# An attention block of a fused four-layer kernel: its first half of the tokens is taken ahead of, and between, the down products of the feed-forward before it

## The chip, the core and the metric

The kernel runs on one core of a Trainium2 chip. A core has TensorE (PE, matrix products, with its weight loads PEld), VectorE (DVE), ScalarE (ACT), GpSimd (POOL) and SyncE (SP, which only issues transfers here); each runs its own stream of instructions in order, and they wait for each other by semaphores. The metric is the time of one execution on the device in microseconds (us).

## What is computed

A token array of 4 x 256 rows of 256 elements (1024 tokens) passes through four cross-attention layers with one context of 4 x 64 rows. The change lies at the seam of the last two. Layer 2 ends with a feed-forward, layer 3 is a 16-head attention and a second feed-forward:

```python
# layer 2, its end
h = _layer_norm(x, ln_mlp_scale, ln_mlp_offset)
h = jax.nn.gelu(h @ w_fc1 + b_fc1, approximate=False) @ w_fc2 + b_fc2
x = x + h
# layer 3
x = layer_norm(hidden_states, ln1_w, ln1_b)
q = (x @ q_w + q_b)                      # 16 heads of 16
scores = jnp.einsum('bhqd,bhkd->bhqk', q, k) * scale   # masked, softmax over 64 keys
out = jnp.einsum('bhqk,bhkd->bqhd', attn, v) @ cproj_w + cproj_b
hidden = out + residual
y = layer_norm(hidden, ln2_w, ln2_b)
return hidden + (jax.nn.gelu(y @ fc_w + fc_b, approximate=True) @ proj_w + proj_b)
```

Everything is float32; the feed-forwards split each operand in a high and a low part and add three products.

## The kernel before

The 1024 tokens are eight tiles of 128 rows, q = 0 to 7; a "half" is four of them (512 tokens). The residual stream xB stays on the chip, one tile per q. All four layers are in one program, and the order on each engine is simply the order in which the code is written for that engine. Three parts of wide PSUM (wide_ps, slots 0 to 2 of 1024 columns) and two of narrow PSUM (narrow_ps, slots 0 and 1) are handed out in turn by a ring (`take_wide`, `take_narrow`): PE waits until the user before has drained the slot. Attention scores take wide slots 0 and 1 (SCORES), transposed probabilities slot 2 (TURNS).

A feed-forward (`mlp(n, ...)`, n = 0, 1, 2; feed-forward 1 is layer 2's, 2 is layer 3's) goes for each half over four "up" tiles (12 products of 128x512 each, L518); ACT applies the gelu into scoresb, DVE splits it in two parts (hidden, L1468 and L1469), and the "down" products (48 for a pair of tiles q, L537) leave the result in narrow PSUM. The order on PE is: up tiles of half 0, up tile 0 of half 1, down of tiles 0 to 3, up tiles 1 to 3 of half 1, down of tiles 4 to 7.

On each down result DVE runs `stream_norm`: it normalises the tile before (L1420, once POOL has taken the power -1/2 of the variance, L1768), adds the residual (L1440) and takes the statistics (L1407, L1408, L1412). POOL also adds a bias row to xB for the next layer (`add_row`, L1764).

Between the two feed-forwards stands attention 3. PE turns the norms of both halves (`norm_turn(5)`, L483; ACT empties them with scale and bias, L1111), makes the queries (`queries`, L496, two tiles of 256 columns by all tokens, emptied by ACT into qT), and then runs eight units, one for each q. A unit is: scores S (PE, L937), "front" on DVE (scale and mask L1484, maximum L1488, negated maximum L1489), shift on POOL (L1781) and exponential on ACT (L1236 for four heads, L1239 for the rest), "middle" on DVE (sum L1508, reciprocal L1513), normalisation on POOL (L1792; units 6 and 7 on DVE, L1518), transposes T of the probabilities (PE, L570; ACT copies them to probsT), values (PE, L949; ACT empties them into qT), projection (PE, L561), and `stream_norm` 6 on DVE. The units are software-pipelined: scores are three steps ahead, values one behind, the projection two behind. When all eight are through, norms 6 of half 0 are turned and emptied, DVE splits them (`x_parts`, L1452 and L1454), and feed-forward 2 begins.

`idle_products` (L470) are products whose result is overwritten; they keep PE running where it would wait: among the last turned norms of (ln, 5), ahead of the first scores, of the first T and of the first up tile. The feed-forward 2 weights are loaded by SP once the last down product of feed-forward 1 is through, are cast by ACT (`mlp_high`, L233) and split by DVE (`weights_low`, L239).

## Time and profile before

| | us |
|---|---|
| median of three runs | 750.37 (742.66 to 752.0) |
| the profiled execution, its time | 744.77 |
| its span, first to last instruction | 743.0 |
| PE busy | 676.0 (91%) |
| DVE busy | 487.4 (66%) |
| ACT busy | 362.9 (49%) |
| POOL busy | 311.9 (42%) |

The span is what the trace shows; 1.8 us lie around it. Shares of busy time are means over stretches with different limits, so the rows that follow further below are read by stretch: feed-forward 1 ends near 620 us, attention 3 runs to about 690 us, and feed-forward 2 takes the rest. PE's granted clock over the whole span is 0.97 of full speed.

### The profile page before, as it was taken

What the parts mean: (1) busy time and instruction counts of PE and PEld (TensorE: products, weight loads), DVE (VectorE), ACT (ScalarE), POOL (GpSimd) and SP (SyncE); (2) the same over time, 40 slices, a digit from 0 to 9 for tenths busy, and PEclk for the clock granted to TensorE, in tenths of its full rate; (3) what the DMA queues carried; (4) which work ended last, traced back from release to release, by engine and by line L of the source; (5) the groups of instructions that cost most, each with busy time, mean ns of one, the idle gap of its engine ahead of it and who ended that gap; (6) DMA issues with size and microseconds to landing.
All of it is one profiled execution on the core that took longest, in us unless ns stands there. A gap on an engine that the chain in (4) does not pass through costs nothing.

```text
span 743.0 us, 11768 instructions
## 1 busy us (share of the span) xinstructions
PE 676.0 (91%) x4312; PEld 480.8 (65%) x4312; DVE 487.4 (66%) x848; ACT 362.9 (49%) x963; POOL 311.9 (42%) x306
## 2 busy tenths in 40 slices
PE   8789999898998887699999999999998999987898
PEld 7555556466983554567746877764776897455698
DVE  4356568757359999856555774436587774698544
ACT  2144444437344777555656535746651422585311
POOL 5034264534017999375135556004356223483100
PEclk9788999999999999999999999999999999998999
DMA  7955675000015000072420002230000003000000
GB/s 201 252 157 159 152 208 139 2 30 1 1 50 178 1 0 3 0 228 86 143 84 1 2 1 85 86 115 0 1 0 1 1 2 113 1 1 1 0 29 30
DMA packets 41010, 47.24 MB, mean 64 GB/s; under 512 B 5793, under 2 KB 35066, under 8 KB 40954
## 3 DMA queue, kind: packets, MB, share of 16 engines
q1 hardware_dynamic: 39784, 45.47, 20.9%
q10 hardware_dynamic: 1170, 1.02, 0.6%
q8 instruction: 35, 0.57, 0.3%
q14 instruction: 21, 0.17, 0.1%
HBM read 38.24 MB, written 8.13 MB: 62 GB/s over the span
## 4 chain that ended last, share of the span: by engine, by line
PE 62%; DVE 24%; ACT 5%; issue 3%; POOL 3%; DMA 2%; ACTq 0%; SPq 0%; DVEq 0%; POOLq 0%
PE narrow_ps L537 9%; PE wide_ps L518 8%; PE wide_ps L890 7%; PE narrow_ps L912 6%; PE wide_ps L832 5%; PE narrow_ps L720 5%; PE wide_ps L873 4%; DVE mx L1488 3%; DVE scoresb L1484 3%; PE wide_ps L570 3%; PE wide_ps L860 3%; DVE sums L1508 2%; PE wide_ps L656 2%; DVE mx L1570 2%; DVE region L1643 2%
## 5 line engine op out<-in xcount | busy, mean ns | idle before, releaser
L1768 POOL TENSOR_TENSOR rstd<-veps,mhalf 128x1 f32<-128x1 f32 x56 | 33.2, 594 | 163.4 <-DVE veps L1412 157.2
L1792 POOL TENSOR_TENSOR probs<-scoresb,rcp 128x1024 f32<-128x1024 f32 x36 | 70.2, 1950 | 26.9 <-DVE rcp L1513 26.8
L1111 ACT ACTIVATE probsT<-wide_ps 128x1024 f32<-128x1024 f32 x40 | 41.1, 1027 | 63.5 <-PE wide_ps L570 63.4
L537 PE MATMUL narrow_ps<-wstream_r,hidden 128*128 128x256 f32 x576 | 70.9, 284 | 0.3 <-DVE xB L1440 0.3
L537 PEld LDWEIGHTS narrow_ps<-wstream_r,hidden 128*128 128x128 f32 x576 | 70.4, 191 | 1.1 <-DVE xB L1440 0.5
L518 PE MATMUL wide_ps<-xq_r,wstream_r 128*128 128x512 f32 x192 | 63.7, 415 | 3.2 <-DVE xq_r L1452 3.2
L1570 DVE TENSOR_REDUCE mx<-wide_ps 128x2 f32<-128x640 f32 x64 | 49.5, 817 | 22.5 <-PE wide_ps L656 22.4
L570 PEld LDWEIGHTS wide_ps<-ident,probs 128*128 128x128 f32 x320 | 36.5, 143 | 42.3 <-issue 39.7
L570 PE MATMUL wide_ps<-ident,probs 128*128 128x128 f32 x320 | 43.1, 278 | 20.6 <-POOL probs L1792 16.3
L832 PE MATMUL wide_ps<-scoresb_r,probs_r 128*128 128x256 f32 x256 | 54.2, 295 | 6.5 <-DVE wstream_r L1624 4.2
L890 PE MATMUL wide_ps<-region,actT 128*128 128x512 f32 x128 | 57.3, 595 | 1.4 <-ACT scoresb L1250 1.4
L912 PE MATMUL narrow_ps<-region,probsT 128*128 128x256 f32 x256 | 57.7, 379 | 0.0
L1168 ACT ACTIVATE scoresb<-wide_ps,col 128x512 f32<-128x512 f32 x48 | 30.4, 685 | 55.0 <-PE wide_ps L518 54.7
L1764 POOL TENSOR_TENSOR xB<-xB,rows 128x256 f32<-128x256 f32 x40 | 30.3, 765 | 54.4 <-DVE rows L1695 53.8
L832 PEld LDWEIGHTS wide_ps<-scoresb_r,probs_r 128*128 128x128 f32 x256 | 41.6, 189 | 17.1 <-issue 10.5
L912 PEld LDWEIGHTS narrow_ps<-region,probsT 128*128 128x128 f32 x256 | 47.5, 190 | 5.8
L1624 DVE TENSOR_TENSOR wstream_r<-wstream,probs_r 128x256 fp32r<-128x256 f32 x64 | 30.7, 523 | 30.3 <-ACT probs_r L1323 30.3
L1781 POOL TENSOR_TENSOR scoresb<-scoresb,mx 128x768 f32<-128x768 f32 x24 | 36.8, 1535 | 26.5 <-DVE negmx L1489 26.4
L518 PEld LDWEIGHTS wide_ps<-xq_r,wstream_r 128*128 128x128 f32 x192 | 37.5, 199 | 12.9 <-DVE xq_r L1452 4.4
L1250 ACT ACTIVATE scoresb<-wide_ps,negmx 128x64 f32<-128x64 f32 x128 | 39.3, 336 | 12.6 <-DVE negmx L1499 12.5
L1440 DVE TENSOR_TENSOR xB<-narrow_ps,xB 128x256 f32<-128x256 f32 x48 | 20.1, 419 | 34.5 <-PE narrow_ps L537 23.6
L890 PEld LDWEIGHTS wide_ps<-region,actT 128*128 128x128 f32 x128 | 23.8, 190 | 28.9 <-issue 23.9
(198 smaller groups left out, 1591.0 us busy)
## 6 DMA issues: line engine op xcount, KB each, us to landing
wstream<-in_L_xattn_wk SPq DMA_DIRECT2D x8, 512.0 KB, 3.9
wstream<-in_L_xattn_wv SPq DMA_DIRECT2D x8, 512.0 KB, 5.2
wstream<-in_L_xattn_wo SPq DMA_DIRECT2D x8, 512.0 KB, 3.9
qrow<-qscratch SPq DMA_DIRECT2D x16, 192.0 KB
xq<-in_wqT SPq DMA_DIRECT2D x6, 512.0 KB, 4.9
kscratch<-kparts SPq DMA_DIRECT2D x8, 320.0 KB, 2.5
qscratch<-qparts SPq DMA_DIRECT2D x8, 256.0 KB, 3.1
wstream<-in_L_xattn_mlp_w SPq DMA_DIRECT2D x4, 512.0 KB, 4.3
```

The lines of the kernel that those rows point to most:

```text
L518: m = mm(ps[:, j * 512:(j + 1) * 512], w1[pw][:, kc, f * P:(f + 1) * P], xparts[px][:, kc, half * 512:(half + 1) * 512], start=kc == 0 and ...
L537: m = mm(ps[:, 0:D], hidden[:, ph, f, qoff((q + i) % 4)], w2[pw][:, f, :], start=f == 0 and part == 0, stop=f == NF - 1 and part == 2)
L570: m = nc.tensor.transpose(ps[:, j * P:(j + 1) * P], probs[:, u % 2, j * P:(j + 1) * P], ident[:])
L720: m = mm(ps[32 * j:32 * j + 32, o:o + S], lhs, rhs, start=k in (0, 5), stop=k in (4, 7))
L832: last = mm(ps[:, m * 256:(m + 1) * 256], w[:, m, kc, :], cparts[:, part, kc, :], start=kc == 0 and i == 0, stop=kc == NC - 1 and i == 2)
L890: m = mm(ps[:, g * 512:(g + 1) * 512], actT[:, c, qoff(q)], G[:, c, 8 * g:8 * g + 8, b * T:(b + 1) * T], start=c == 0, stop=c == NC - 1)
L912: m = mm(ps[:, 0:D], probsT[:, u % 2, r * P:(r + 1) * P], VW[:, q // 2, r, :], start=r == 0, stop=r == 7)
L1111: nc.scalar.activation(dst, src, ACT.Identity, **kw).then_inc(ring.drained[ring.slot(key)], 1)
L1250: ins = nc.scalar.activation(scoresb[:, u % 3, h * T:(h + 1) * T], wide_ps[:, wide.slot(key), h * T:(h + 1) * T], ACT.Exp, scale=SCALE2, b ...
L1570: v.tensor_reduce(mx0[:, half % 2, qh, pl:pl + 3:2], ps[:, :, 0:KEYS0], AX, ALU.max).then_inc(wide.drained[wide.slot(key)], 1)
L1781: g.tensor_tensor(s3[:, DIRECT:], s3[:, DIRECT:], mx[:, u % 3, DIRECT:].unsqueeze(2).broadcast_to([P, 16 - DIRECT, T]), ALU.subtract).then ...
L1792: g.tensor_tensor(probs[:, u % 2, :].rearrange("p (h k) -> p h k", h=16), s3, rcp[:, u % 3, :].unsqueeze(2).broadcast_to([P, 16, T]), ALU. ...
```

## The change

Attention 3 is no longer a block of its own between the feed-forwards. `mlp` gets two hooks, `early` (called after each up tile of half 1) and `rest` (called in place of the down products of tiles 4 to 7). On PE, the norms of half 0 are turned after up tile 2 of half 1, the queries of half 0 are made after up tile 3 (a new `queries_half`: four products of 128x512 in one wide slot), and a hand-written list `attend3` runs units 0 to 3 around the down products of tiles 4 to 7. Norms 5 of tiles 4 to 7, the queries of half 1 and units 4 to 7 follow; norms 6 of half 0 are turned, emptied and split in the middle of these, not at the end. The idle products among the turned norms and ahead of the first scores are gone; those ahead of the first T and of the first up tile stay. ACT, DVE and POOL have lists of their own in the same spirit. No product, transfer or vector instruction is added or taken away beside these idle products; the two query empties of 1024 columns become four of 512.

```diff
@@ pe
+            def queries_half(layer, w, half, among):
+                ps, filled = take_wide(("q", layer, half), 2, among)
+                for c in range(NC):
+                    for kc in range(NC):
+                        m = mm(ps[:, c * 512:(c + 1) * 512], w[:, kc, c * P:(c + 1) * P],
+                               actT[:, kc, half * 512:(half + 1) * 512], start=kc == 0, stop=kc == NC - 1)
+                m.then_inc(filled, 1)
...
                 for fp in range(1, NF // 2):
                     up(1, fp)
+                    if early:
+                        early(fp)
+                if rest:
+                    rest(down)
+                    return
...
+            def early3(fp):
+                if fp == 2:
+                    norm_turn(5, (0,))
+                if fp == 3:
+                    pe.wait_ge(load["w3"], 32)
+                    pe.wait_ge(*wide.empty((("ln", 5), 0)))
+                    queries_half(3, w3[0], 0, TURNS)
+            def attend3(down):
+                scores3(0)
+                scores3(1)
+                down(4)
+                scores3(2)
+                turn3(0)
+                scores3(3)
+                turn3(1)
+                values3(0)
+                down(6)
+                values3(1)
+                turn3(2)
+                project3(0)
+                values3(2)
+                turn3(3)
+                project3(1)
+                values3(3)
+                project3(2)
+                norm_turn(5, (1,), SCORES)
+                project3(3)
+                pe.wait_ge(*wide.empty((("ln", 5), 1)))
+                queries_half(3, w3[0], 1, TURNS)
+                scores3(4)
+                scores3(5)
+                norm_turn(6, (0,), TURNS)
+                scores3(6)
+                turn3(4)
+                scores3(7)
+                turn3(5)
+                values3(4)
+                turn3(6)
+                values3(5)
+                project3(4)
+                turn3(7)
+                values3(6)
+                project3(5)
+                values3(7)
+                project3(6)
+                project3(7)
@@ act
+            norm_turned(5, "L3_ln1_w", "L3_ln1_b", (1,))
+            queries_half(3, "L3_q_b", 1)
+            norm_turned(6, "L3_ln2_w", "L3_ln2_b", (0,))
+            exp3(4)
+            exp3(5)
+            turned3(4)
+            exp3(6)
+            weights_high2(0)
+            turned3(5)
+            exp3(7)
+            weights_high2(1)
+            attended3(4)
+            turned3(6)
+            attended3(5)
+            turned3(7)
+            weights_high2(2)
+            attended3(6)
+            attended3(7)
+            weights_high2(3)
@@ dve
+            def attend3():
+                front3(0)
+                front3(1)
+                middle3(0)
+                middle3(1)
+                residual5(4)
+                residual5(5)
+                front3(2)
+                front3(3)
+                middle3(2)
+                residual5(6)
+                residual5(7)
+                middle3(3)
+                norm(5, 7)
+                for q in range(4):
+                    residual6(q)
+                norm(6, 3)
+                front3(4)
+                front3(5)
+                x_parts(2, 0, [wide.empty((("ln", 6), 0))])
+                middle3(4)
+                front3(6)
+                middle3(5)
+                front3(7)
+                weights_low(2, 0)
+                middle3(6)
+                residual6(4)
+                middle3(7)
+                weights_low(2, 1)
+                for q in range(5, NQ):
+                    residual6(q)
+                norm(6, NQ - 1)
@@ pool
+            shift3(0)
+            shift3(1)
+            normalize3(0)
+            normalize3(1)
+            rstd_of(5, 4)
+            rstd_of(5, 5)
```

Where this puts the instructions is seen best from the streams themselves. The first place is PE at the start of attention 3, before. L496 are the queries, L470 idle products, L937 scores, L570 the first T:

```order
L496 MATMUL wide_ps<-actT,wsmall 128x512 [waits wide2_drained]
L496 MATMUL wide_ps<-actT,wsmall 128x512
L470 MATMUL wide_ps<-rows,ident 128x512 [waits wide0_drained]
L470 MATMUL wide_ps<-rows,ident 128x512
L937 MATMUL wide_ps<-region,xq 128x512 [waits kbd_ready,wide1_drained,wide0_drained]
L937 MATMUL wide_ps<-region,xq 128x512
L937 MATMUL wide_ps<-region,xq 128x512 [waits wide1_drained]
L937 MATMUL wide_ps<-region,xq 128x512
L937 MATMUL wide_ps<-region,xq 128x512 [waits wide0_drained]
L937 MATMUL wide_ps<-region,xq 128x512
L937 MATMUL wide_ps<-region,xq 128x512 [waits wide1_drained]
L937 MATMUL wide_ps<-region,xq 128x512
```

The same place in the change, with its own line numbers: L493 are the queries of half 0, L940 scores, L544 down products:

```order
L493 MATMUL wide_ps<-actT,wsmall 128x512 [waits wide2_drained,wide0_drained,loaded_w3]
L493 MATMUL wide_ps<-actT,wsmall 128x512 x3
L940 MATMUL wide_ps<-region,xq 128x512 [waits kbd_ready,wide2_drained,wide0_drained]
L940 MATMUL wide_ps<-region,xq 128x512
L940 MATMUL wide_ps<-region,xq 128x512 [waits wide2_drained,wide1_drained]
L940 MATMUL wide_ps<-region,xq 128x512
L544 MATMUL narrow_ps<-wstream_r,hidden 128x256 [waits hidden_split,narrow0_drained]
L544 MATMUL narrow_ps<-wstream_r,hidden 128x256 x5
L544 MATMUL narrow_ps<-wstream_r,hidden 128x256 [waits hidden_split]
L544 MATMUL narrow_ps<-wstream_r,hidden 128x256 x5
```

The first two score tiles now stand ahead of 48 down products, and their queries come from half 0 alone; before, both query tiles and a pair of idle products were ahead, and four score tiles in a row followed. The second place is DVE near the end of the units, in the change: L1615 multiplies the probabilities of unit 6, L1532 to L1504 are residual 4 with its statistics, then come the sum, reciprocal and multiply of unit 7:

```order
L1615 TENSOR_TENSOR probs<-scoresb,rcp 128x1024 [waits wide2_filled,probs_normalized,rcp_ready]
L1532 TENSOR_TENSOR xB<-narrow_ps,xB 128x256 [waits row_added,narrow0_filled]
L1499 BN_STATS stats<-xB 128x6 [waits narrow0_drained]
L1500 BN_AGGR mv<-stats 128x2 [waits dve_step]
L1504 TENSOR_SCALAR veps<-mv 128x1 [waits dve_step]
L1605 TENSOR_REDUCE sums<-scoresb 128x12 [waits exp_done]
L1610 RECIPROCAL rcp<-sums 128x16 [waits dve_step]
L1615 TENSOR_TENSOR probs<-scoresb,rcp 128x1024 [waits wide2_filled,probs_normalized,rcp_ready]
```

Before, the same multiply of unit 6 (L1518) was followed by a weights split, the normalisation of tile 2 and residual 3, whose projection stands ahead of the T of unit 6 in PE's stream:

```order
L1518 TENSOR_TENSOR probs<-scoresb,rcp 128x1024 [waits wide2_filled,probs_normalized,rcp_ready]
L239 TENSOR_TENSOR wstream_r<-wstream,wstream_r 128x1024 [waits mlp_weights_high]
L1420 TENSOR_SCALAR xn<-xB,mv,rstd 128x256 [waits rstd_ready]
L1440 TENSOR_TENSOR xB<-narrow_ps,xB 128x256 [waits row_added,narrow0_filled]
L1407 BN_STATS stats<-xB 128x6 [waits narrow0_drained]
L1408 BN_AGGR mv<-stats 128x2 [waits dve_step]
L1412 TENSOR_SCALAR veps<-mv 128x1 [waits dve_step]
```

What moved there is that residuals 0 to 3 are no longer between the fronts of units 4 to 7, and that the residual between the multiplies of units 6 and 7 is now that of tile 4, whose projection stands behind the T of unit 6. The third place is PE at the end of the block in the change: projections (L573), values (L955), idle products (L470) and the first up products (L525):

```order
L573 MATMUL narrow_ps<-wsmall,xq 128x256 [waits narrow1_drained,narrow0_drained]
L573 MATMUL narrow_ps<-wsmall,xq 128x256
L955 MATMUL narrow_ps<-probsT,region 32x128 [waits wide2_drained,narrow1_drained]
L955 MATMUL narrow_ps<-probsT,region 32x128 x7
L573 MATMUL narrow_ps<-wsmall,xq 128x256 [waits narrow1_drained,narrow0_drained]
L573 MATMUL narrow_ps<-wsmall,xq 128x256
L573 MATMUL narrow_ps<-wsmall,xq 128x256 [waits narrow1_drained]
L573 MATMUL narrow_ps<-wsmall,xq 128x256
L470 MATMUL wide_ps<-rows,ident 128x512 [waits wide1_drained]
L470 MATMUL wide_ps<-rows,ident 128x512 x2
L525 MATMUL wide_ps<-xq_r,wstream_r 128x512 [waits mlp_weights_split,mlp_input_split]
L525 MATMUL wide_ps<-xq_r,wstream_r 128x512
```

Before, the turned norms 6 of half 0 (L483) stood between the last two projections; now feed-forward 2's input is made earlier, and the last projections run straight into the idle products.

## Rows read from the trace of the kernel before

**Rows 1.** Table of stretches: length, busy us (count) of PE, PEld, DVE, ACT, POOL, clock, DMA.

```profile
600.00:620.00 20.00, 19.73 (x131) 18.02 (x130) 15.05 (x28) 3.81 (x6) 6.15 (x8) 1.00 0.01 2
620.00:640.00 20.00, 19.31 (x79) 10.94 (x78) 7.32 (x14) 7.18 (x12) 3.94 (x6) 1.00 0.32 106
640.00:660.00 20.00, 18.06 (x111) 10.27 (x112) 19.02 (x30) 15.84 (x55) 16.68 (x12) 1.00 0.00 0
660.00:680.00 20.00, 13.38 (x112) 8.84 (x110) 19.19 (x36) 13.62 (x38) 10.85 (x11) 0.83 0.00 1
```

**Rows 2.** Timeline of PE: start, us busy, line, operation, count, idle before and releaser.

```profile
600.26 0.63 PE L518 MATMUL wide_ps<-xq_r,wstream_r 128*128 128x512 f32 x2
...
625.92 7.12 PE L496 MATMUL wide_ps<-actT,wsmall 128*128 128x512 f32 x16
...
634.59 5.31 PE L937 MATMUL wide_ps<-region,xq 128*128 128x512 f32 x12
...
650.02 0.64 PE L949 MATMUL narrow_ps<-probsT,region 128*32 128x128 f32 x16
...
654.43 1.13 PE L561 MATMUL narrow_ps<-wsmall,xq 128*128 128x256 f32 x4
...
666.76 1.06 PE L570 MATMUL wide_ps<-ident,probs 128*128 128x128 f32 x8 [2.57 <-POOL probs L1792]
...
678.53 1.13 PE L570 MATMUL wide_ps<-ident,probs 128*128 128x128 f32 x8
...
685.52 2.74 PE L470 MATMUL wide_ps<-rows,ident 128*128 128x512 f32 x6
```

**Rows 3.** Chain of work that ended last, in order of time: start, us, what.

```profile
588.74 11.69 PE narrow_ps L537 x96
600.43 8.19 PE wide_ps L518 x36
...
673.47 1.94 PE wide_ps L570 x8
...
691.76 4.16 PE wide_ps L518 x10
```

**Rows 4.** Timeline of DVE, same columns.

```profile
636.51 1.23 DVE L1484 SCALAR_TENSOR_TENSOR scoresb<-wide_ps,mask 128x1024 f32<-128x1024 f32 x1 [10.92 <-PE wide_ps L937]
...
639.11 1.23 DVE L1484 SCALAR_TENSOR_TENSOR scoresb<-wide_ps,mask 128x1024 f32<-128x1024 f32 x1
...
641.70 0.94 DVE L1508 TENSOR_REDUCE sums<-scoresb 128x12 f32<-128x768 f32 x1
...
650.65 1.16 DVE L1484 SCALAR_TENSOR_TENSOR scoresb<-wide_ps,mask 128x1024 f32<-128x1024 f32 x1
...
677.16 1.23 DVE L1518 TENSOR_TENSOR probs<-scoresb,rcp 128x1024 f32<-128x1024 f32 x1
...
681.34 0.42 DVE L1440 TENSOR_TENSOR xB<-narrow_ps,xB 128x256 f32<-128x256 f32 x1
...
684.02 0.41 DVE L1440 TENSOR_TENSOR xB<-narrow_ps,xB 128x256 f32<-128x256 f32 x1
```

**Rows 5.** Timelines of ACT and POOL, same columns.

```profile
626.12 1.45 ACT L1111 ACTIVATE actT<-wide_ps,col 128x512 f32<-128x512 f32 x2 [2.92 <-PE wide_ps L483]
...
640.78 0.84 ACT L1239 ACTIVATE scoresb<-scoresb 128x768 f32<-128x768 f32 x1
...
572.18 8.15 POOL L1826 TENSOR_TENSOR region<-kT,head 128x512 f32<-128x512 f32 x8
...
643.30 1.91 POOL L1792 TENSOR_TENSOR probs<-scoresb,rcp 128x1024 f32<-128x1024 f32 x1
...
682.71 0.55 POOL L1768 TENSOR_TENSOR rstd<-veps,mhalf 128x1 f32<-128x1 f32 x1 [1.47 <-DVE veps L1412]
```

**Rows 6.** Table of stretches of 2 us, columns as in rows 1.

```profile
674.00:676.00 2.00, 2.00 (x23) 1.60 (x21) 1.90 (x7) 0.56 (x1) 0.00 (x0) 0.50 0.00 0
...
692.00:694.00 2.00, 2.00 (x6) 1.54 (x6) 0.00 (x0) 0.00 (x0) 0.00 (x0) 0.59 0.00 0
```

More of the change, by code:

```diff
@@ L477, in turn @@
                         q = 4 * half + j
-                        if key == ("ln", 5) and q >= 6:
-                            idle_products(ps[:, 512 + j * P:512 + (j + 1) * P], 6, P)
                         if ready:
@@ L1135, in plain_turned, with queries_half @@
                      wide_ps[:, wide.slot(key), :].rearrange("p (c n) -> p c n", c=NC), wide, key, bias=one[:])
+            def queries_half(layer, b, half):
+                key = ("q", layer, half)
+                act.wait_ge(*wide.full(key))
+                for c in range(NC):
+                    evac(qT[:, c, half * 512:(half + 1) * 512], wide_ps[:, wide.slot(key), c * 512:(c + 1) * 512], wide, key,
+                         bias=column(b, c))
             def queries(layer, b):
@@ L1177, in mlp @@
                             spread_keys1(i)
+                        if early and half:
+                            early(fp)
             def probs_turned(u):
@@ new lines, in exp3, with turned3, attended3, weights_high2 @@
+            def exp3(q):
+                exp(base["3"] + q)
+            def turned3(q):
+                probs_turned(base["3"] + q)
+            def attended3(q):
+                key = ("ao", 3, q)
+                act.wait_ge(*narrow.full(key))
+                for c in range(NC):
+                    evac(qT[:, c, qoff(q)], narrow_ps[:, narrow.slot(key), c * P:(c + 1) * P], narrow, key,
+                         bias=column("L3_v_b", c))
+            def weights_high2(chunk):
+                act.wait_ge(load["mlp3"], 32)
+                mlp_high(nc.scalar.copy, 2, chunk).then_inc(w_high, 1)
@@ new lines, in _ @@
+            mlp(1, ACT.Gelu, "L2_b_fc1", (4, "L2_ln_mlp_scale", "L2_ln_mlp_offset"), early3)
+            exp3(0)
+            exp3(1)
+            turned3(0)
+            exp3(2)
+            turned3(1)
+            attended3(0)
+            exp3(3)
+            attended3(1)
+            turned3(2)
+            attended3(2)
+            turned3(3)
+            attended3(3)
+            norm_turned(5, "L3_ln1_w", "L3_ln1_b", (1,))
+            queries_half(3, "L3_q_b", 1)
+            norm_turned(6, "L3_ln2_w", "L3_ln2_b", (0,))
@@ L1455, in x_parts, with mlp @@
                                 ).then_inc(x_split, 1)
-            def mlp(n, k, residual, late=None):
+            def mlp(n, k, residual, late=None, early=None, rest=None):
                 for half in range(2):
@@ L1473, in mlp @@
                             x_parts(n, 1, [wide.empty((("ln", k), 1))])
+                        if early and half:
+                            early(fp)
+                    if rest and half:
+                        rest()
+                        return
                     for q in range(half * NQ // 2, (half + 1) * NQ // 2):
@@ L1741, in _, with residual5, residual6, front3 @@
-            x_parts(2, 0, [wide.empty((("ln", 6), 0))])
+            def residual5(q):
+                stream_norm(5, q, q - 1 if q not in (0, 4) else None, ("down", 1, q), xB, 5)
+            def residual6(q):
+                stream_norm(6, q, q - 1 if q not in (0, 4) else None, ("proj", 4, q), xB, 6)
+            def front3(q):
+                front(base["3"] + q, 0.25, mask3[:, q // 2, :].unsqueeze(1).broadcast_to([P, 16, T]))
+            def middle3(q):
+                middle(base["3"] + q)
@@ L1933, in _, with shift3, normalize3, rows5 @@
             spread_keys(3, kT3, kbd3, head16, 8)
[L1934 to L1936 removed]
+            def shift3(q):
+                shift(base["3"] + q)
+            def normalize3(q):
+                normalize(base["3"] + q)
+            def rows5(q):
+                pool.wait_ge(xn_ready, 5 * NQ + q + 1)
+                add_row(q, xB, xB, "L3_cproj_b")
+            def rows6(q):
+                pool.wait_ge(xn_ready, 6 * NQ + q + 1)
+                add_row(q, xB, xB, "L3_proj_b")
+            for q in range(4):
+                rstd_of(5, q)
+                if q:
+                    rows5(q - 1)
+            rows5(3)
+            shift3(0)
[4 more added lines that the diff above has]
+            rstd_of(5, 5)
+            shift3(2)
+            shift3(3)
+            normalize3(2)
+            rstd_of(5, 6)
+            rstd_of(5, 7)
+            normalize3(3)
+            for q in range(4):
+                rstd_of(6, q)
+            for q in range(4, NQ):
+                rows5(q)
+            shift3(4)
+            shift3(5)
+            normalize3(4)
+            shift3(6)
+            normalize3(5)
+            shift3(7)
+            for q in range(4):
+                rows6(q)
+            for q in range(4, NQ):
+                rstd_of(6, q)
+                if q > 4:
+                    rows6(q - 1)
+            rows6(NQ - 1)
 def kernel(**inputs):
```

71 lines of the change are left out of this document (17 added, 54 removed).

## The prediction

> **What bounds the kernel now.** I read the table of stretches first. From 600 to 620 us TensorE (PE) is busy 19.73 of 20 us: feed-forward 1 is bound by its products. From 640 to 680 VectorE (DVE) is busy 19.02 and 19.19 of 20 us, and PE has slack: the third attention is bound by DVE. Between them DVE has only 7.32 us of work in 20 [rows 1]. The DVE timeline names this hole: 10.92 us idle ahead of the first mask-and-scale at 636.51 [rows 4], while PE makes eight query products (6.96 us) and scores [rows 2]. The change wants to put attention work into that hole and under the down products. So I follow two things through the new program: when DVE gets its first score tile, and when PE ends the first up tile of feed-forward 2. What comes after that tile is the same code in both kernels, and is 743.0 - 695.9 = 47.1 us [rows 3].
>
> **Prices.** Back to back on PE: 12 up products 2.73 us (8.19/3), 48 down products 5.85 (11.69/2) [rows 3]; four query products 3.48 (half of the eight), one score tile 1.73 (5.31 for three), value products 0.57, projection 1.0, eight transposes 0.95, three idle products 2.6 [rows 2]. DVE: a "front" (scale and mask, maximum, negate) 2.60, from start to start [rows 4]; a "middle" (sum, reciprocal) 1.15, the 0.94 us sum and about 0.2 behind it; the multiply by the reciprocal for units 6 and 7 1.2 [rows 4]. Residual, statistics and the normalisation behind it take 2.68 us when DVE must wait for the power on GpSimd (POOL, 0.55 us) [rows 4, 5], and 1.6 where other DVE work lies between (my value: 2.68 less about 1.1 of wait and slower normalisation). ScalarE (ACT) empties a half tile of norms in 1.45 and is done with an exponential about 2.4 us after a front (end of 640.78 + 0.84 against the front's end near 639.2) [rows 5]; a normalisation on POOL is 1.9 us [rows 5].
>
> **Step 1, the start moves forward.** The last three up tiles start at 600.26 [rows 2]. Now follow on PE: 8.19 of up products, 0.87 of transposes of norms 0 to 3 (DVE has normalised row 3 when PE comes to it: one instruction behind the first split of half 1), 3.48 of queries: 612.8. PE then waits 1.6 us for ACT to empty the queries (1.45), because two score tiles are ahead of the down products; S0 is ready at 616.1. Before, it was ready at 636.5. Step 1 gives 20.4 us.
>
> **Step 2, units 0 to 3 with four residuals of feed-forward 1 between them.** DVE: fronts 0, 1 until 621.35. Exponential 1 is done at 623.75, middle 1 at 624.95. Residual 4 ends at 626.2; residual 5 has the normalisation of row 4 ahead of it, whose power stands on POOL behind the normalisation of unit 1 (625.0 to 626.9), so DVE has residual 5 done at 629.1. Fronts 2 and 3 take it to 634.3, middle 2 to 635.45. PE: S1 617.85, down 4 and 5 623.7, S2 625.4, three idle products 628.0, T0 628.95, S3 630.7, T1 631.6, values 0 632.2, and then down 6 and 7. Row 7 goes into the bank of values 0, which ACT empties only at 635.6 (behind exponential 2 and T1): 1.2 us more, 639.3. The residuals are done at 642.45, middle 3 at 643.6, normalised by POOL 645.6, T3 646.6.
>
> From there a serial chain starts that the old kernel doesn't have at this place: projection 1, values 3 (648.25), projection 2 (it needs the bank that residual 1 frees), transposes of norms 4 to 7 (650.1), ACT (651.65), four queries (655.2), ACT (656.7), S4 (658.5). DVE works through residuals 0 to 3 beside it, each waiting for its power or its projection, until 654.9, and then stands for 3.6 us. Front 4 starts at 658.55. Before, units 0 to 3 took from 636.51 to front 4 at 650.65, 14.1 us [rows 4]; now they take 42.4 us. Step 2 costs 28.3 us, of which 11.7 are the down products that lay outside before. If the queries of half 1 were free, 5 us of it would be gone; nothing hides them.
>
> **Step 3, units 4 to 7.** From front 4 to the last probabilities the old kernel takes 650.65 to 678.3 = 27.7 us, and DVE is nearly full [rows 1, 4]. Four residuals have moved out of this stretch (6.3 us) and the input parts of feed-forward 2 came in (about 1.9). New waits: ACT has the norms of half 0 ahead of exponential 4 (middle 4 ends 667.05), T4 holds S7 back in PE's order until 670.0, so front 7 starts at 671.75 after 1 us idle, and residual 4 stands ahead of middle 7 and waits for a projection that needs values, ACT's copy of the weights and T6: DVE idle from 677.95 to 680.55. The last probabilities are ready at 684.2: 25.7 us. Step 3 gives 2.0.
>
> **Step 4, the tail.** Before: last probabilities 678.3, then transposes, two values, residuals 3 to 7, the turned norms and the split, 691.76 until up products run without a wait [rows 3, 4], 13.4 us; the idle products at 685.52 lay under it [rows 2]. Now feed-forward 2 needs only half 0, long split. But PE's own order has T7 (685.2), values 6, projection 5, values 7 (which waits for ACT: T7's copy, a cast of weights, the copy of values 6: 687.7), projections 6 and 7, 690.3, and three idle products that hide under nothing any more, 692.9. That is 8.7 us. Step 4 gives 4.7.
>
> **Step 5, the first up tile.** It took 4.16 us, at a granted clock of 0.59 in its first part [rows 3, 6]; at full clock it takes 2.73. Gives 1.5, if the clock is high.
>
> Sum: -20.4 + 28.3 - 2.0 - 4.7 - 1.5 = -0.3 us; the first up tile ends at 695.6 instead of 695.9.
>
> **The clock, the one term that I can only bound.** Before, PE ran little after 663 (13.38 us of 660 to 680 [rows 1], with gaps like the 2.57 us at 666.76 [rows 2]), and from 674 to 676 the granted clock is 0.50 [rows 6], the lower level, 1.2 GHz: transposes that take 1.13 took 1.94 [rows 2, 3]. It cost little, as DVE had its own work. In the new order PE waits 6.2 us for T4 (662.85 to 669.05), 3.4 for T6 and 3.8 for T7, and what it then runs is on the path. Lower bound 0. Upper bound, all of it at the lower level from S7 on: S7, T6, values, projection, T7, two values, three projections, idle products and up tile, 13.4 us at full clock, so 13.4 us more. I take 2.0, as if one short spell doubled S7 or the T6 group (1.7 or 2.5): the old spell had a longer quiet stretch ahead of it.
>
> The page TensorE: Matmul & The Clock Gate of the Trainium skill (section HAM oscillation) speaks against the change here: bursts of matmuls parted by waits each start at the lower clock, and pay again and again. By that rule the sum would take the upper bound. This trace agrees that quiet stretches lead to 0.50, but it has one such spell in a stretch with many gaps.
>
> **Result.** -0.3 + 2.0 = +1.7 us against the profiled execution (743.0 span, 744.77 time, so 746.5). The median of the three runs, 750.37, lies 5.6 above that execution, so the number for a median is 750.4 + 1.7 = 752.
>
> **Rivals.**
> A. The overlap pays (chance 0.24). My walk has some 18 us in which DVE stands between 616 and 693. If the waits that hang on exact arrival are shorter (T4 holding S7, row 7's bank, residual 4 ahead of middle 7, together about 5 us) and the serial chain after T3 is 2 us shorter, 7 us come back: 752 - 1.7 - 7 = 743. For it: DVE's work from front 0 on is only about 56 us (8 x 2.6, 8 x 1.15, 2 x 1.2, 12 x 1.6, 4.2 for splits). Against: most waits follow from the order on an in-order engine. Perfect filling would give 18 us, 732. The page Perfetto Trace Analysis (Optimization Strategy) of the Trainium skill advises to interleave stretches with different busiest engines; this is that rule's case, and 732 to 743 what it would bring here.
> B. The clock falls and stays low behind the gaps (chance 0.17): +7 to +13 over the sum without clock, 757 to 763. It decides from the point at which PE's quiet time ahead of T4 is followed by gaps before T6 and T7; over 2% it needs the upper bound and another 2 us.
> C. The start moves less than the change means to, since something that I took for hidden holds S0, such as the key blocks that POOL spreads: chance 0.03. They were done at 580.3 (572.18 + 8.15 [rows 5]), 34 us ahead of the new S0. If S0 were 5 us late, DVE and all behind it would be too, 757.
> The forecast, -3 to +7 about the old time, 747 to 757, has 0.56.
>
> **Numbers.** Eight in ten between 742 and 761: rival A down to 742 and B up to 761. About 2% either way, 15 us, is what a measurement of this kernel can tell from no change. Faster by more needs nearly perfect filling, 0.05; slower by more needs B's upper end and something on top, 0.06; within, 0.89.
>
> **What would show it.** Step 1: a first front near 616. Step 2: a DVE gap of 3 to 4 us ahead of the fifth front, at 655 to 659, ended by score products; a front 4 near 651 would prove A. Step 3: a PE gap of about 6 us before the fifth transposes, residual 4 waiting some 2.6 us with middle 7 behind it. Step 4: the idle products run directly behind the last projection. Clock: full in 670 to 690 if my 2.0 is right, 0.50 over 10 us if B is. I am wrong if front 4 comes before 654 or up tile 0 ends outside 690 to 702.

## The result and the profile after

| | before | after |
|---|---|---|
| median of 20 runs, us | 746.32 (740.94 to 752.0) | 752.32 |
| profiled execution, its span | 743.0 | 749.6 |
| PE busy | 676.0 | 671.0 (90%) |
| DVE busy | 487.4 | 486.7 (65%) |
| granted clock over the span | 0.97 | 0.97 |

The changed kernel takes 1.0081 times as long, with an interval of [1.0058, 1.0104]: some 6 us more, a real loss and under the 2% of the three classes. One of the 20 executions of the changed kernel took 868.14 us at a granted clock of 0.73; it is not in the ratio. The forecast was 1.7 us more. That its figure of 752 lies beside 752.32 is luck: it was counted from the median of three runs, 750.4, and over 20 runs the old kernel's median is 4 us lower. The difference is what the steps predicted, and it was forecast at less than a third of its size: 1.7 us where the ratio gives 6.0 (4.3 to 7.8, the interval by 746.3).

The table of stretches of the kernel after, columns as in [rows 1]:

```profile
600.00:620.00 20.00, 18.60 (x83) 12.90 (x82) 14.96 (x21) 9.13 (x19) 6.23 (x6) 1.00 0.01 2
620.00:640.00 20.00, 18.47 (x139) 14.12 (x138) 13.80 (x28) 10.00 (x33) 11.21 (x10) 1.00 0.00 1
640.00:660.00 20.00, 14.66 (x87) 8.74 (x86) 10.39 (x29) 6.56 (x12) 7.92 (x11) 1.00 0.31 106
660.00:680.00 20.00, 9.30 (x50) 5.66 (x48) 16.51 (x21) 11.92 (x40) 10.61 (x6) 0.83 0.00 0
680.00:700.00 20.00, 14.58 (x89) 9.80 (x90) 10.37 (x22) 8.00 (x14) 7.06 (x10) 0.74 0.00 1
```

DVE's hole of 620 to 640 is half filled (13.80 us of work for 7.32). But from 640 to 680, where it had been full (19.02 and 19.19), it now has 10.39 and 16.51 us, and from 660 to 700 neither engine is full. No engine bounds this part: it is a chain of handovers. Up to 660 the granted clock is 1.00 in every row, so nothing is seen there of a cost of the idle products that the change takes away. The DVE timeline of the kernel after shows the first front and the waits that matter below. L1581 is the front's scale and mask, L1512 a normalisation, L1532 a residual, L1605 the sum of a middle, L1615 the multiply of units 6 and 7, L1546 the split of feed-forward 2's input, L1560 its first hidden cast:

```profile
615.77 1.23 DVE L1581 SCALAR_TENSOR_TENSOR scoresb<-wide_ps,mask 128x1024 f32<-128x1024 f32 x1 [3.54 <-PE wide_ps L940]
...
627.28 0.41 DVE L1512 TENSOR_SCALAR xn<-xB,mv,rstd 128x256 f32<-128x256 f32 x1 [1.38 <-POOL rstd L1902]
...
658.98 1.23 DVE L1581 SCALAR_TENSOR_TENSOR scoresb<-wide_ps,mask 128x1024 f32<-128x1024 f32 x1 [4.25 <-PE wide_ps L940]
...
664.89 2.38 DVE L1546 TENSOR_TENSOR actT_r<-actT,xq_r 128x1024 fp32r<-128x1024 f32 x1
...
675.17 1.22 DVE L1581 SCALAR_TENSOR_TENSOR scoresb<-wide_ps,mask 128x1024 f32<-128x1024 f32 x1 [3.08 <-PE wide_ps L940]
...
680.16 1.23 DVE L1615 TENSOR_TENSOR probs<-scoresb,rcp 128x1024 f32<-128x1024 f32 x1
685.60 0.42 DVE L1532 TENSOR_TENSOR xB<-narrow_ps,xB 128x256 f32<-128x256 f32 x1 [4.21 <-PE narrow_ps L573]
...
688.08 1.22 DVE L1615 TENSOR_TENSOR probs<-scoresb,rcp 128x1024 f32<-128x1024 f32 x1
...
705.12 0.69 DVE L1560 CAST hidden<-scoresb 128x1024 fp32r<-128x1024 f32 x1 [2.56 <-ACT scoresb L1222]
```

The chain of waits of the kernel after, from the middle of unit 4 to the first up tile (start, us, what). L582 are transposed probabilities, L955 values, L573 projections, L470 idle products, L525 the up products:

```profile
668.49 1.91 POOL probs L1926
...
670.54 1.94 PE wide_ps L582 x8
672.48 2.67 PE wide_ps L940 x4
...
681.54 1.94 PE wide_ps L582 x8
683.48 1.01 PE narrow_ps L955 x16
684.49 1.09 PE narrow_ps L573 x4
...
689.45 1.94 PE wide_ps L582 x8
691.39 1.01 PE narrow_ps L955 x16
692.40 2.00 PE narrow_ps L573 x4
694.40 0.74 PE narrow_ps L955 x16
695.14 1.95 PE narrow_ps L573 x8
697.09 2.58 PE wide_ps L470 x6
699.66 2.79 PE wide_ps L525 x12
```

The three T of this chain (T4, T6 and T7; T5 is not on it) stand at 1.94, the length that [rows 3] show once; [rows 2] have such groups at 1.06 and 1.13. The first up tile ends at 702.45 (before: 695.9), and the rest of the program is as long as it was.

One measure serves for all that follows, **the seam**: from the start of the last three up tiles of feed-forward 1 (600.26 before [rows 2], 599.62 after) to the first hidden cast of feed-forward 2. The cast in DVE's timeline of the kernel before, then the start in PE's timeline of the kernel after:

```profile
698.58 0.69 DVE L1468 CAST hidden<-scoresb 128x1024 fp32r<-128x1024 f32 x1 [6.88 <-ACT scoresb L1168]
```

```profile
599.62 0.63 PE L525 MATMUL wide_ps<-xq_r,wstream_r 128*128 128x512 f32 x2
```

Before, the seam is 698.58 - 600.26 = 98.3 us; after, 705.12 - 599.62 = 105.5. It is 7.2 us longer, and independent of where the earlier phases of an execution happened to end. Each seam is read from one execution, but the readings repeat well: in the changed kernel and all its variants the first front stands 16.14 to 16.17 us behind the start, and in the nine that leave the queries of half 1 where they are front 4 stands 59.33 to 59.36 us behind it.

### The profile page after: what moved, and what is told of

Read it like the earlier page. It is cut to its first block, busy times and chain, and to the rows that moved or that the text cites. A ratio compares the mean times of both kernels' runs of the same rounds, so it can differ in the third digit from the quotient of the medians.

```text
span 749.6 us, 11721 instructions
## 1 busy us (share of the span) xinstructions
PE 671.0 (90%) x4284; PEld 477.6 (64%) x4284; DVE 486.7 (65%) x848; ACT 363.9 (49%) x965; POOL 313.1 (42%) x306
## 4 chain that ended last, share of the span: by engine, by line
PE 62%; DVE 23%; ACT 5%; POOL 3%; issue 3%; DMA 3%; ACTq 0%; SPq 0%; DVEq 0%; POOLq 0%
PE narrow_ps L544 8%; PE wide_ps L525 7%; PE wide_ps L902 7%; PE narrow_ps L924 6%; PE wide_ps L844 5%; PE narrow_ps L732 4%; PE wide_ps L885 4%; DVE mx L1585 3%; PE wide_ps L582 3%; DVE scoresb L1581 3%; PE wide_ps L872 3%; DVE sums L1605 2%; PE wide_ps L668 2%; POOL probs L1926 2%; DVE mx L1667 2%
## 5 line engine op out<-in xcount | busy, mean ns | idle before, releaser
L582 PE MATMUL wide_ps<-ident,probs 128*128 128x128 f32 x320 | 44.7, 286 | 32.7 <-POOL probs L1926 21.8
L544 PE MATMUL narrow_ps<-wstream_r,hidden 128*128 128x256 f32 x576 | 71.4, 285 | 1.5 <-ACT xq L1158 1.5
L544 PEld LDWEIGHTS narrow_ps<-wstream_r,hidden 128*128 128x128 f32 x576 | 70.3, 192 | 2.9 <-ACT xq L1158 1.7
L582 PEld LDWEIGHTS wide_ps<-ident,probs 128*128 128x128 f32 x320 | 38.0, 147 | 52.6 <-issue 50.7
L525 PE MATMUL wide_ps<-xq_r,wstream_r 128*128 128x512 f32 x192 | 62.9, 410 | 1.3 <-DVE xq_r L1544 1.3
L1532 DVE TENSOR_TENSOR xB<-narrow_ps,xB 128x256 f32<-128x256 f32 x48 | 20.1, 418 | 43.9 <-PE narrow_ps L544 23.9
L525 PEld LDWEIGHTS wide_ps<-xq_r,wstream_r 128*128 128x128 f32 x192 | 36.9, 196 | 10.3 <-DVE xq_r L1544 1.7
```

Source lines behind the costliest of these rows:

```text
L525: m = mm(ps[:, j * 512:(j + 1) * 512], w1[pw][:, kc, f * P:(f + 1) * P], xparts[px][:, kc, half * 512:(half + 1) * 512], start=kc == 0 and ...
L544: m = mm(ps[:, 0:D], hidden[:, ph, f, qoff((q + i) % 4)], w2[pw][:, f, :], start=f == 0 and part == 0, stop=f == NF - 1 and part == 2)
L582: m = nc.tensor.transpose(ps[:, j * P:(j + 1) * P], probs[:, u % 2, j * P:(j + 1) * P], ident[:])
```

## The experiments

Eleven kernels ran. All but one are the changed kernel with an edit; ratios are against the kernel before, on the same chip.

| run | edit | seam, us | ratio |
|---|---|---|---|
| the kernel before | | 98.3 | 1 |
| the change | | 105.5 | 1.0081 [1.0058, 1.0104] |
| middle_first | middle 7 ahead of residual 4 | 100.0 | 1.0014 [0.9986, 1.0042] |
| kept_busy | idle products ahead of T4, T6, T7 | 102.4 | 1.0077 [1.0050, 1.0103] |
| split_later | middle 4 ahead of the split | 104.0 | 1.0082 [1.0047, 1.0118] |
| queries_earlier | queries of half 1 ahead of values 3 | 105.6 | 1.0105 [1.0045, 1.0164] |
| scores7_first | S7 ahead of T4 | 104.0 | 1.0084 [1.0054, 1.0115] |
| no_idle_up | no idle products ahead of the up tile | 103.0 | 1.0057 [1.0035, 1.0079] |
| three_edits | middle_first, scores7_first, no_idle_up | 96.6 | 0.9991 [0.9967, 1.0014] |
| dve_reordered | scores7_first, no_idle_up, a new DVE order | 94.3 | 0.9938 [0.9907, 0.9968] |
| before_no_idle | the kernel before, no idle products | 98.4 | 1.0014 [0.9995, 1.0032] |
| clock_held | dve_reordered, idle products ahead of T4, T6 | 94.2 | 0.9967 [0.9947, 0.9988] |
| reordered_queries | dve_reordered and queries_earlier | 93.1 | 0.9940 [0.9920, 0.9961] |

**middle_first**: is it residual 4, waiting with middle 7 behind it?

```diff
                 middle3(6)
-                residual6(4)
                 middle3(7)
+                residual6(4)
```

> The changed kernel with one line swapped on DVE: middle 7 (sum, reciprocal, multiply of unit 7) ahead of residual 4. Theory 1 (waits that follow from the written order on in-order engines eat the gain): DVE no longer stands 4.2 us at 685.60 for projection 4 with middle 7 behind it; exponential 7 is done at 681.2, so the last probabilities come near 683.8 instead of 689.3, and the whole is 4 to 5.5 us faster than the changed kernel (ratio to the kernel before about 1.001 to 1.003). Theory 2 (the lower clock of PE is what costs): the tail stays as slow, at most 1 us comes back, ratio 1.007 or more.

Measured: 5.5 us of the 7.2 are gone with two lines swapped. DVE's timeline of this run, then PE's:

```profile
678.54 1.23 DVE L1615 TENSOR_TENSOR probs<-scoresb,rcp 128x1024 f32<-128x1024 f32 x1
679.70 0.94 DVE L1605 TENSOR_REDUCE sums<-scoresb 128x12 f32<-128x768 f32 x1
680.67 0.25 DVE L1610 RECIPROCAL rcp<-sums 128x16 f32<-128x16 f32 x1
680.96 1.23 DVE L1615 TENSOR_TENSOR probs<-scoresb,rcp 128x1024 f32<-128x1024 f32 x1
684.00 0.42 DVE L1532 TENSOR_TENSOR xB<-narrow_ps,xB 128x256 f32<-128x256 f32 x1 [1.81 <-PE narrow_ps L573]
```

```profile
683.79 1.04 PE L582 MATMUL wide_ps<-ident,probs 128*128 128x128 f32 x8
...
685.34 1.13 PE L573 MATMUL narrow_ps<-wsmall,xq 128*128 128x256 f32 x4
```

The multiply of unit 7 follows that of unit 6 by 2.42 us, not 7.92 (688.08 - 680.16). PE can use 4.0 us of these 5.5, as T7 now runs straight behind projection 4 (it starts 5.25 us behind the multiply of unit 6, not 9.29). The other 1.4 us come from the clock: PE has no quiet stretch ahead of T7, T7 takes 1.04, the next projection 1.13, not 1.94 and 2.00, and from the start of T7 to the first up product it is 8.2 us, not 9.65. A wait on DVE had bought a slow clock on PE as well.

**kept_busy**: is it the clock?

```diff
+                if u - base["3"] in (4, 6, 7):
+                    idle_products(ps, {4: 6, 6: 4, 7: 3}[u - base["3"]])
```

> The changed kernel with 6, 4 and 3 idle products ahead of T4, T6 and T7, in waits of 7.3, 5.0 and 3.9 us. Theory 1: the granted clock stays full, T4, S7, T6, values, T7 and projections run at full speed, but the waits remain; what comes back is the doubled part on the path: T4 0.9, S7 1.0, T6 0.9, T7 0.9, values and projections about 1.5, in all 3 to 5 us, ratio 1.002 to 1.004, and the order still costs the rest. Theory 2: all of the 6.6 us comes back, ratio 1.000 or less. If the clock is no cause at all, nothing changes, 1.008.

Measured: 3.1 us of the seam, inside the 3 to 5 of theory 1, but the ratio shows only 0.3 us of it. By their intervals taken together the two ratios can be some 2.6 us off each other, so the time doesn't confirm this gain. T4, T6 and T7 took 1.09 each, the wait of residual 4 fell from 4.21 to 2.82, near the 2.6 of the forecast. But S7 was slower than in the change (3.52 for 2.87 in PE's timeline). PE's timeline of this run:

```profile
664.40 5.40 PE L470 MATMUL wide_ps<-rows,ident 128*128 128x512 f32 x12
671.76 1.09 PE L584 MATMUL wide_ps<-ident,probs 128*128 128x128 f32 x8 [1.96 <-POOL probs L1928]
672.69 3.52 PE L942 MATMUL wide_ps<-region,xq 128*128 128x512 f32 x4
```

So the clock is a real term, and this filling did not remove all of it.

**split_later**: is it the long split (2.38 us) ahead of middle 4?

```diff
-                x_parts(2, 0, [wide.empty((("ln", 6), 0))])
                 middle3(4)
+                x_parts(2, 0, [wide.empty((("ln", 6), 0))])
```

> The changed kernel with middle 4 ahead of the input split of feed-forward 2 on DVE. Theory 1: exponential 4 is done at 665.07, so middle 4 starts there, not at 667.19, T4 comes 2.1 us earlier, and with it S7 and all behind: 2 us faster than the changed kernel, ratio 1.005. Theory 2: the gap ahead of T4 shrinks from 7.3 to 5.2 us, and PE may keep the higher clock, then 3 to 5 us faster, ratio 1.002 to 1.004.

Measured: 1.5 us of the seam, nothing to be seen in the time; both theories had 2 us or more. Front 7 came earlier against the first front, but residual 4 then waited 5.14 us, not 4.21: what is won ahead of it is waited for there.

**queries_earlier**: is it the serial chain ahead of front 4? PE takes the turned norms and the queries of half 1 ahead of values 3, and ACT follows:

```diff
                 values3(2)
+                norm_turn(5, (1,), SCORES)
                 turn3(3)
                 project3(1)
+                pe.wait_ge(*wide.empty((("ln", 5), 1)))
+                queries_half(3, w3[0], 1, TURNS)
                 values3(3)
                 project3(2)
-                norm_turn(5, (1,), SCORES)
                 project3(3)
-                pe.wait_ge(*wide.empty((("ln", 5), 1)))
-                queries_half(3, w3[0], 1, TURNS)
```

> The changed kernel with norms 4 to 7 turned ahead of T3 and the queries of half 1 ahead of values 3, on PE and ACT. Theory 1 (the serial chain T3, projections, turned norms, queries, S4 is what lets DVE stand 4.25 us at 658.98): S4 comes about 2.5 to 3.5 us earlier, the gap shrinks to 1 to 2 us, the whole is 2.5 to 3.5 us faster than the changed kernel, ratio 1.004. Rival: the residuals of units 2 and 3 come later by what the queries take, DVE waits there instead, and less than 1 us comes back, ratio 1.007 to 1.009.

Measured: no gain, as the rival had it. DVE's timeline of this run shows the gap ahead of front 4 gone and a new one ahead of residual 2, whose projection now stands behind the queries:

```profile
652.39 0.42 DVE L1532 TENSOR_TENSOR xB<-narrow_ps,xB 128x256 f32<-128x256 f32 x1 [3.27 <-PE narrow_ps L573]
...
657.35 1.21 DVE L1581 SCALAR_TENSOR_TENSOR scoresb<-wide_ps,mask 128x1024 f32<-128x1024 f32 x1
```

**scores7_first**: is it T4, holding S7 in PE's order?

```diff
                 scores3(6)
-                turn3(4)
                 scores3(7)
+                turn3(4)
```

> The changed kernel with S7 ahead of T4 on PE. Theory 1 (an in-order PE makes front 7 wait behind T4): the 3.08 us that DVE stands at 675.17 go, S7 runs at full clock, front 7 starts near 672.1; from there exponential 7 and middle 6 come up to 3 us earlier, T6 with them: 2.5 to 3.5 us faster than the changed kernel, ratio 1.004. Theory 2 (the clock costs): the gap ahead of T4 becomes 5.5 us and T4 to T7 stay slow; 1 us at most from S7.

Measured: 1.5 us of the seam, nothing to be seen in the time, where theory 1 had 2.5 to 3.5. Front 7 no longer waits, but DVE then waits 1.94 us for ACT's cast of the weights and residual 4 waits 4.37 in place of 4.21.

**no_idle_up**: what do the bared idle products cost, and was that to be had in the kernel before, too?

```diff
-                    if n and half == 0 and fp == 0:
+                    if n == 1 and half == 0 and fp == 0:
                         idle_products(ps, 3)
```

> The changed kernel without the three idle products ahead of the first up tile of feed-forward 2 (those of feed-forward 1 stay). If they hide under nothing now and only delay: 2.6 us faster than the changed kernel, ratio 1.0045. Rival: they raise the clock for the up tile (0.53 granted from 690 to 695), and without them the up tile takes 4.2 us instead of 2.8: then 1.1 us faster, ratio 1.0065.

> The kernel before, with one edit: the three idle products ahead of feed-forward 2's first up tile are gone. It tells whether what no_idle_up won (2.5 us) belongs to the change or was there to be had before. In the kernel before the idle products run from 685.52 to 688.26 and PE then waits anyway, until 690.09, for DVE's split: they are hidden. Theory (their cost is laid bare by the change alone): 0 us; if PE's clock drops for the first up tile because of the longer quiet stretch, up to 2 us slower. Rival (the idle products cost in either kernel, so no_idle_up says nothing of the change): 2 to 2.7 us faster, 0.3%.

Measured: 2.5 us of the seam in the changed kernel, and 0 (98.4 for 98.3) in the kernel before, where PE waits 4.48 us with nothing to do. Their whole length (2.58) is on the path because of the change alone, as step 4 had it.

**three_edits and dve_reordered**: do the edits add up, and is the rest in DVE's order? dve_reordered has this in place of middle_first's swap:

```diff
-                x_parts(2, 0, [wide.empty((("ln", 6), 0))])
                 middle3(4)
                 front3(6)
                 middle3(5)
                 front3(7)
-                weights_low(2, 0)
+                x_parts(2, 0, [wide.empty((("ln", 6), 0))])
                 middle3(6)
-                residual6(4)
+                weights_low(2, 0)
                 middle3(7)
+                residual6(4)
```

> The changed kernel with middle 7 ahead of residual 4, S7 ahead of T4, and no idle products ahead of the first up tile. Theory 1: the parts add up, -5.5, -3 and -2.6 us, 11 us faster than the changed kernel and 3 to 5 us faster than the kernel before, ratio 0.994 to 0.997. Theory 2: the gains overlap, since S7's wait and middle 7's wait are parts of one chain: ratio 0.999 to 1.001.

> As the kernel with three edits, and DVE's list of units 4 to 7 also rewritten: middle 4, front 6, middle 5, front 7, and only then the input split, with the split of the weights behind middle 6 and middle 7 ahead of residual 4. Theory 1: T4 comes 2 us earlier and all of the fronts run without a wait: another 1 to 2.5 us, ratio 0.991 to 0.995. Theory 2: as the kernel with three edits, since the last probabilities are bound by DVE's sum of work, which is the same.

Measured: three_edits wins 8.9 us of the seam (the single edits 5.5 + 1.5 + 2.5 = 9.5) and is the old kernel's equal in time: on the seam the parts nearly add up, while the ratio is that of the second theory. dve_reordered wins 11.2 and is 0.6% faster than the kernel before, and so faster than both. From 660 to 680 DVE is busy again (18.4 of 20 us), though the clock is as low as in the change. Table of stretches of this run, columns as in [rows 1]:

```profile
660.00:665.00 5.00, 1.50 (x8) 0.71 (x7) 4.05 (x7) 3.02 (x12) 3.52 (x3) 0.96 0.00 0
665.00:670.00 5.00, 2.73 (x13) 2.22 (x12) 4.86 (x7) 3.91 (x11) 4.66 (x3) 0.50 0.00 0
670.00:675.00 5.00, 2.27 (x26) 1.46 (x24) 4.93 (x5) 4.62 (x14) 5.00 (x5) 0.84 0.00 0
675.00:680.00 5.00, 5.00 (x46) 3.34 (x46) 4.58 (x9) 2.37 (x4) 1.56 (x2) 0.67 0.00 0
```

**clock_held and reordered_queries**: what is left in dve_reordered, the clock or the chain ahead of front 4?

```diff
+                if u - base["3"] in (4, 6):
+                    idle_products(ps, {4: 4, 6: 3}[u - base["3"]])
```

> dve_reordered with four idle products ahead of the fifth transposes (where PE waited 3.50 us) and three ahead of the seventh (2.73 us). It asks what the clock costs once DVE's order is mended. dve_reordered had the granted clock at 0.50 from 665 to 670 and at 0.67 from 675 to 680, transposes at 1.69 and 1.94 and a projection pair at 2.08. Theory (the clock is a small term, since DVE is nearly full there and sets the pace): clock 1.00 in 660 to 680, T5 near 1.1 us, and the stretch from front 0 to the first hidden cast of feed-forward 2 shorter by 0 to 1.5 us against 78.1. Rival (the clock was most of what is left): 3 us or more shorter. A third way: the idle products themselves are late, T6 moves by up to 0.5 us and nothing is won.

> dve_reordered with the queries of half 1 taken ahead of values 3, as in queries_earlier. In queries_earlier front 4 came only about 1 us earlier, since residual 2 waited instead, and it gave 0 us. Theory (an in-order DVE queue gives what it gains at one place back at the next: residuals 2 and 3 now wait, and front 4 starts behind them): -0.5 to +0.5 us against dve_reordered, a ratio of 0.993 to 0.995 against the kernel before. Rival (the serial chain ahead of front 4 is the bound, once the units behind it are tight): the 4.25 us gap ahead of front 4 closes and 2 us or more are won, 0.991 or less.

Measured: clock_held wins nothing of the seam (94.2 for 94.3), and nothing in the time (0.9967 for 0.9938, with intervals that overlap). PE's timeline of this run:

```profile
669.36 1.09 PE L584 MATMUL wide_ps<-ident,probs 128*128 128x128 f32 x8
673.41 1.94 PE L584 MATMUL wide_ps<-ident,probs 128*128 128x128 f32 x8 [2.96 <-POOL probs L1928]
...
676.47 4.17 PE L470 MATMUL wide_ps<-rows,ident 128*128 128x512 f32 x6
680.47 1.04 PE L584 MATMUL wide_ps<-ident,probs 128*128 128x128 f32 x8
```

T4 is fast, but nobody waits for it. T5 is slow again. The filling ahead of T6 ran at the low clock itself, 4.17 us where 2.74 were meant, and T6 starts 20.5 us behind front 4, not 19.1 (674.01 - 654.87): the third way of the expectation, by 1.4 us where it had up to 0.5. Behind it the higher clock gives as much back: from the start of T6 to the first up product it takes 8.6 us, in dve_reordered 10.0. So the low clock still costs some 1.5 us in dve_reordered, and this way of holding it costs the same. reordered_queries closes the gap ahead of front 4 and wins 1.2 us of the seam, more than its theory allowed and less than its rival asked; its ratio cannot be told from dve_reordered's.

## Why the forecast was right and wrong, step by step

Measured as the forecast counts them, the five steps are -20.1, +29.1, +2.6, -3.0 and -1.4, together +7.2 us on the seam; forecast were -20.4, +28.3, -2.0, -4.7 and -1.5, and +2.0 for the clock. The range held, but not by much: the difference of 6.0 to 7.2 us lies at the upper edge of the -3 to +7 that the forecast gave itself and as near to the lower edge of rival B (+7 over the sum without the clock). By one of its own signs the forecast was wrong: up tile 0 was to end by 702 and ended at 702.45. The sign for the 2.0 failed too: the clock was to be full from 670 to 690 and was at 0.58 to 0.79 in three of the four stretches of 5 us there.

All predicted times are shifted by 0.64 us below, the difference of the two starts.

**Step 1 (-20.4) was right.** The first front was due at 616.1 - 0.64 = 615.5 and came at 615.77. Rival C (S0 late) is out.

**Step 2 (+28.3) was 0.8 us short.** With the 0.3 of step 1, front 4 was due at 657.9 and came at 658.98, with 4.25 us of idle DVE ahead of it for the 3.6 of the forecast. The order of events was as walked: 1.53 us for the bank of values 0 (forecast 1.2), 1.38 for the power of residual 5. The serial chain of transposes, ACT, queries, ACT, scores was at each piece a little longer: it was 0.4 us late at the end of T3 and 1.1 at the end of S4. I had priced products back to back and left out the 0.1 to 0.2 us of each handover.

**Step 3 (-2.0) was wrong by 4.7 us, and step 4 (-4.7) by 1.7.** Front 4 to front 7: forecast 13.2 us, measured 675.17 - 658.98 = 16.2. The split took 2.38 us; with its cast I had put about 1.9 for both, and they took 3.1. Then T4 took 1.94 and S7 2.67 where the prices were 0.95 and 1.73. Front 7 to the last probabilities: forecast 12.45, measured 689.3 - 675.17 = 14.1, and most of the excess is the wait of residual 4 (4.21 for 2.6) behind a slow T6 and slow values. From there to the first up product: forecast 8.7, measured 699.66 - 689.3 = 10.4, with the idle products bare, as foreseen. PE's waits ahead of T4 and T6 were forecast at 6.2 and 3.4 us and measured at 7.28 and 4.96; the one ahead of T7 was right (3.8 and 3.88). **Step 5** was right (2.79 for 2.73).

**The term that failed is the clock, taken at 2.0.** The slow instructions of the chain of waits, less their prices: three T (0.99 each), S7 (0.94), values 5 and 6 (0.44 each), a projection (1.00), values 7 (0.17), together 6.0 us. With the 1.1 by which front 4 was late and the 1.2 of the split and its cast this makes 8.3 against the 7.5 by which the steps together were late; where the other 0.8 had slack is not shown. The reason that I gave for 2.0, one short spell, was wrong. Table of stretches of the kernel after, columns as in [rows 1]:

```profile
665.00:670.00 5.00, 0.00 (x0) 0.00 (x0) 4.93 (x5) 2.13 (x10) 2.69 (x2) 0.74 0.00 0
670.00:675.00 5.00, 4.46 (x13) 2.93 (x14) 2.02 (x4) 2.49 (x10) 3.72 (x3) 0.58 0.00 0
675.00:680.00 5.00, 1.58 (x25) 1.14 (x23) 4.72 (x6) 3.88 (x11) 2.07 (x1) 1.00 0.00 0
680.00:685.00 5.00, 3.46 (x27) 2.70 (x28) 1.36 (x2) 3.77 (x7) 4.03 (x5) 0.66 0.00 0
685.00:690.00 5.00, 1.12 (x6) 0.75 (x5) 4.23 (x8) 0.18 (x1) 0.55 (x1) 0.79 0.00 0
690.00:695.00 5.00, 5.00 (x43) 3.27 (x41) 1.29 (x4) 2.49 (x4) 0.00 (x0) 0.53 0.00 0
```

The clock fell, rose and fell again, three spells behind three waits of 7.28, 4.96 and 3.88 us. Rival B named this mechanism. Its price of 7 to 13.4 was above the 6.0 found on the chain, and its picture, low throughout, was not what happened: T5, between T4 and T6, ran in 1.04. Its upper bound was also added up wrong: the prices of the pieces that it lists make 14.7 us, not 13.4. The page TensorE: Matmul & The Clock Gate of the Trainium skill (HAM oscillation) describes this, bursts that each pay at the lower clock; this trace agrees in kind, at 6.0 us and not the upper bound of 13.4.

**The clock follows from the waits and adds to them.** kept_busy, which held it for T4, T6 and T7 but not for S7, won 3.1 us of the seam; middle_first, which only swaps two lines on DVE, won 5.5, and 1.4 of these are the clock that it had back at T7. In dve_reordered the clock is at 0.50 again and costs some 1.5 us, which the idle products of clock_held could not win net. What costs most is DVE's order: residual 4 with middle 7 behind it, which step 3 named and sized at 2.6, where it is worth 5.5 with what it does to the clock.

**Rival A, that the overlap pays,** lost in the order as written. But DVE stands some 25 us between 615 and 696 (18 in my walk), and two of the three waits that A listed (T4 holding S7, residual 4 ahead of middle 7) are among those that dve_reordered mends. It ends 0.6% below the kernel before: 4.0 us of the seam (98.3 - 94.3), where A wanted 7. Of these, 2.5 us are the idle products, which A did not count; so the reordering alone is worth some 1.5 us against the kernel before (an estimate, 4.0 - 2.5: no run has the new order with the idle products left in).

What stays open: whether the gains of split_later and scores7_first are there in the time (1.5 us are 0.2%, inside their intervals), and why kept_busy shows 3.1 us on the seam and 0.3 in the ratio.

## What to carry to other kernels

Work moved forward into an idle hole paid here only once the in-order queue behind it was laid out anew. The start came 20 us earlier, and units 0 to 3, now with down products and residuals between them, took 29 us longer; of the 7.2 us that were lost in the end, 5.5 hung on one residual that waited with the last unit's probabilities behind it. Ask of each instruction that may wait what stands behind it, and put last the one that nobody on the path needs. Price PE work behind a wait of some microseconds at both clocks, and look for idle products whose cover the change takes away.

## What was unexpected of the hardware

**The length of a gap alone doesn't tell the clock.** In kept_busy PE ran 5.40 us of idle products, was quiet for 1.96 us, ran T4 at full speed (1.09) and then S7 slow (3.52): the granted clock is 1.00 until 672 us and 0.50 from 673 to 676. Before, a gap of 2.57 us was followed by transposes at full speed, 1.06 us [rows 2], and the clock stayed at 1.00 for another 4 us, until after 671. What makes the difference these runs don't show.

**The split takes 1.23 us, and up to 2.80 beside POOL.** The view of the tile actT_r in the kernel after (nanoseconds, least, median, most; first and last start):

```profile
L1546 DVE TENSOR_TENSOR actT_r<-actT,xq_r x6: 1226/1226/2375, 156.2 to 711.8; 128x1024 fp32r<-128x1024 f32 x6
```

Four of the six take 1.23 us, the one at 570.12 takes 1.64 and the one at 664.89 takes 2.38. Beside the last ran a subtraction of POOL, which took 1.84 us where the one before it took 1.47. POOL's timeline of the kernel after:

```profile
661.75 1.47 POOL L1915 TENSOR_TENSOR scoresb<-scoresb,mx 128x768 f32<-128x768 f32 x1 [5.07 <-DVE negmx L1586]
664.34 1.84 POOL L1915 TENSOR_TENSOR scoresb<-scoresb,mx 128x768 f32<-128x768 f32 x1 [1.12 <-DVE negmx L1586]
```

In split_later the split starts later and meets another instruction of POOL. POOL's and DVE's timeline of that run:

```profile
668.53 2.22 POOL L1926 TENSOR_TENSOR probs<-scoresb,rcp 128x1024 f32<-128x1024 f32 x1 [0.61 <-DVE rcp L1610]
```

```profile
669.03 2.80 DVE L1546 TENSOR_TENSOR actT_r<-actT,xq_r 128x1024 fp32r<-128x1024 f32 x1
```

The three long splits grow with what POOL's instruction, begun before them, still has to run: by 0.41 us for 0.56 (at 570.12, where an addition of POOL ends at 570.68), by 1.15 for 1.29 (at 664.89) and by 1.57 for 1.72 (split_later). In each it is as if the split waited for POOL's end, less 0.15 us.

The page SBUF — State Buffer of the Trainium skill (SBUF: two separate sides) says that of a DVE instruction with two inputs in SBUF and one of POOL that reads SBUF, the one that starts first has the port pair that they share for its whole length, and the other is blocked until then. These three splits agree with it; the split at 156.21, which began while POOL's power of 128x1 ran, did not grow, and no run separates the two engines.
